# Bias rows, gate and order of the residual addition in a mixture-of-experts stage

### What is the reference?

```
def _L0_ffn_ref(x, router_w, router_b, w1, b1, w2, b2):      # x: layer-normed h
    top1 = argmax(softmax(x @ router_w + router_b))          # 8 experts
    for i in range(8):
        h = x @ w1[i] + b1[i]                                # 256 -> 2 x 1024
        a, g = split(h, 2)
        y = (a * sigmoid(g)) @ w2[i] + b2[i]                 # 1024 -> 256
        out = out + where(top1 == i, y, 0)
    return out                                               # added to h
```

### What does the change do?

The biases become rows of an fp32r tile of 128 partitions: the high part at 0 to 7, the remainder at 32 to 39, zeros elsewhere. A column of ones and zeros for each block, broadcast over 128 columns, picks the expert's rows; it is made with the block list. The bias product opens each bank, ahead of the waits for its other operands. The split runs on ScalarE and VectorE, behind the routing in their programs; the way through DRAM goes. The gate is one instruction, (tanh + 1) * a, and the factor 0.5 moves into the unit copies. The residual addition moves ahead of the second w1 subtraction. The expert's number is no longer read on TensorE.

```diff
-            sp.dma_start(bias[:, 0:B1], b1.rearrange("e (a n) -> (e a) n", n=B1)).then_inc(bias_in, 16)
-            sp.dma_start(bias[:, B1:], b2.rearrange("e (a n) -> (e a) n", n=B2)).then_inc(bias_in, 16)
...
-            sp.wait_ge(bias_split, 1)
-            for a in range(NPART):
-                sp.dma_start(b1p_dram[a].rearrange("(p n) -> p n", p=P), bias3[:, a, 0:B1]).then_inc(bias_sent, 16)
-                sp.dma_start(b2p_dram[a].rearrange("(p n) -> p n", p=P), bias3[:, a, B1:]).then_inc(bias_sent, 16)
...
+            sp.wait_ge(attn_turned, TT // 2)
+            for at in (0, LOW):
+                sp.dma_start(bias1[at:at + EXPERTS, :], b1[:, :]).then_inc(bias_in, 16)
+                sp.dma_start(bias2[at:at + EXPERTS, :], b2[:, :]).then_inc(bias_in, 16)
...
-            for a in range(NPART):
-                pool.affine_select(out=pick_f[:, :, :], in_=pick_f[:, :, :], compare_op=ALU.not_equal, fill=1.0,
...
             def products(out, x, w, stop):
...
-                        pe.matmul(out, x[a][c], w[b][c], start=(start and i == 0 and c == 0), stop=False)
+                        ins = pe.matmul(out, x[a][c], w[b][c], start=False, stop=(stop and i == 2 and c == n - 1))
+                return ins
-            def picked(e):
-                return pick[:, bass.ds(e, 1), :].rearrange("r o p -> r (o p)")
+            def picked(k):
+                return pick[:, k:k + 1].broadcast_to([P, P])
...
-                pe.wait_ge(w1_low, HALVES * k + half + 1)
                 for part in range(2):
...
-                    ins = pe.matmul(psum[:, bank, :], picked(e), b1s[:, cols:cols + HH], start=False, stop=True)
+                    pe.matmul(psum[:, bank, :], picked(k), bias_p[:, cols:cols + HH], start=True, stop=False)
+                    if part == 0:
+                        pe.wait_ge(x_low, k + 1)
+                        pe.wait_ge(w1_low, HALVES * k + half + 1)
+                    ins = products(...)
...
-            def output(e, k, half):
+            def output(k, half):
+                if half == 0:
+                    if k:
+                        pe.wait_ge(y_out, k)
+                    pe.matmul(psum[:, 6, 0:D], picked(k), bias_p[:, 2 * HID:], start=True, stop=False)
                 pe.wait_ge(u_low, HALVES * k + half + 1)
                 pe.wait_ge(w2_low, HALVES * k + half + 1)
-                if half == 0 and k:
-                    pe.wait_ge(y_out, k)
...
-                    pe.matmul(psum[:, 6, 0:D], picked(e), b2s[:, :], start=False, stop=True).then_inc(y_made, 1)
...
             for k in range(BLOCKS + 1):
                 if k < BLOCKS:
-                    e = expert_of(k)
-                    pe.wait_ge(x_low, k + 1)
-                    hidden(e, k, 0)
+                    hidden(k, 0)
...
+            act.wait_ge(bias_zero, 1)
+            act.wait_ge(bias_in, 16 * 4)
+            for at in (0, LOW):
+                act.activation(bias_p[at:at + EXPERTS, 0:2 * HID], bias1[at:at + EXPERTS, :], ACT.Copy).then_inc(bias_high, 1)
+                act.activation(bias_p[at:at + EXPERTS, 2 * HID:], bias2[at:at + EXPERTS, :], ACT.Copy).then_inc(bias_high, 1)
             act.wait_ge(experts_in, 16)
...
-            split_biases()
             for g in range(NG + 1):
                 if g < NG:
...
+            follow(dve.tensor_scalar(pick[:, :], block_f[:, 0, :], row_f[:, :], None, ALU.is_equal))
...
                 dve.wait_ge(tanh_done, n)
-                dve.tensor_scalar(eg[:, half, :], eg[:, half, :], 0.5, 0.5, ALU.mult, ALU.add).then_inc(gate_step, 1)
-                dve.wait_ge(gate_step, n)
                 if k:
                     dve.wait_ge(u_turned, n - HALVES)
-                dve.tensor_tensor(u[:, half, :], psum[:, 2 * half, :], eg[:, half, :], ALU.mult).then_inc(gated, 1)
+                dve.scalar_tensor_tensor(u[:, half, :], eg[:, half, :], 1.0, psum[:, 2 * half, :], ALU.add, ALU.mult
+                                         ).then_inc(gated, 1)
...
+            split_biases()
             dve.wait_ge(blocks_ready, 1)
...
                 units_rest(k, 0)
+                if k:
+                    rows_out(k - 1)
                 if k + 1 < BLOCKS:
                     dve.wait_ge(w1_high, HALVES * (k + 1) + 2)
                     w1_rest(e, 1)
-                if k:
-                    rows_out(k - 1)
```

More of the change, by code:

```diff
@@ L966 @@
 HC = HH // P
-B1 = EXPERTS * 2 * HID // P
-B2 = EXPERTS * D // P
 WSLOTS = 2
@@ L973 @@
 NOWHERE = 1 << 20
+LOW = 32
 def feed_forward_stage(nc, h_dram, o_dram, o_pv, rec, ident, wo_t, bo, router_w, router_b, w1, b1, w2, b2,
-                       b1p_dram, b2p_dram, xs_dram, out):
+                       xs_dram, out):
     with ExitStack() as ctx:
@@ L991, in feed_forward_stage @@
         u = sb("u", [P, HALVES, HH])
-        pick_f = u[0:NPART * EXPERTS, :, :].rearrange("r a n -> r (a n)").rearrange("r (e n) -> r e n", n=P)
         xt = [sb(f"xt{i}", [P, KC, P], F32R) for i in range(2)]
@@ L1011, in feed_forward_stage @@
         xn2t = sb("xn2t", [P, 2, KC, P])
[L1012 to L1016, removed]
+        bias2 = sb("bias2", [LOW + EXPERTS, D])
+        bias_p = sb("bias_p", [P, 2 * HID + D], F32R)
+        row_no = sb("row_no", [P, 1], I32)
+        row_f = sb("row_f", [P, 1])
+        pick = sb("pick", [P, BLOCKS], F32R)
         below_f = sb("below_f", [P, P])
@@ L1077, in feed_forward_stage @@
         bias_split = sem("bias_split")
-        bias_sent = sem("bias_sent")
-        bias_back = sem("bias_back")
+        bias_high = sem("bias_high")
+        bias_zero = sem("bias_zero")
         scattered = sem("scattered")
@@ L1095, in feed_forward_stage @@
         tanh_done = sem("tanh_done")
-        gate_step = sem("gate_step")
         gated = sem("gated")
@@ L1102, in feed_forward_stage @@
         y_sent = [sem(f"y_sent{i}") for i in range(2)]
+        bias1 = attn[0:LOW + EXPERTS, :, :].rearrange("r a n -> r (a n)")
         iota8, expert_row = floats[:, 0:EXPERTS], floats[:, EXPERTS:2 * EXPERTS]
@@ L1146, in pass_on @@
                 sp.wait_ge(experts_in, 16 * (e + 1))
-            sp.wait_ge(bias_split, 1)
-            for a in range(NPART):
-                sp.dma_start(b1p_dram[a].rearrange("(p n) -> p n", p=P), bias3[:, a, 0:B1]).then_inc(bias_sent, 16)
-                sp.dma_start(b2p_dram[a].rearrange("(p n) -> p n", p=P), bias3[:, a, B1:]).then_inc(bias_sent, 16)
-            sp.wait_ge(bias_sent, 16 * 2 * NPART)
-            sp.dma_start(b1s[:, :], b1p_dram.rearrange("a (e n) -> (a e) n", e=EXPERTS)).then_inc(bias_back, 16)
-            sp.dma_start(b2s[:, :], b2p_dram.rearrange("a (e n) -> (a e) n", e=EXPERTS)).then_inc(bias_back, 16)
+            sp.wait_ge(attn_turned, TT // 2)
+            for at in (0, LOW):
+                sp.dma_start(bias1[at:at + EXPERTS, :], b1[:, :]).then_inc(bias_in, 16)
+                sp.dma_start(bias2[at:at + EXPERTS, :], b2[:, :]).then_inc(bias_in, 16)
             for e in range(WSLOTS):
@@ L1182, in _ @@
             pool.memset(below_f[:, :], 1.0).then_inc(made, 1)
-            pool.memset(pick_f[:, :, :], 0.0).then_inc(made, 1)
             pool.memset(pad[:, :], 0.0).then_inc(made, 1)
@@ L1193, in _ @@
             pool.wait_ge(scaled2, 1)
-            pool.wait_ge(made, 10)
+            pool.wait_ge(made, 9)
             pool.iota(pad[:, 2 * D:2 * D + 1].bitcast(I32), pattern=[[1, 1]], base=NOWHERE, channel_multiplier=0
@@ L1198, in _ @@
                                pattern=[[1, P]], channel_multiplier=-1).then_inc(made, 1)
-            for a in range(NPART):
-                pool.affine_select(out=pick_f[:, :, :], in_=pick_f[:, :, :], compare_op=ALU.not_equal, fill=1.0,
-                                   base=-EXPERTS * a, pattern=[[-1, EXPERTS], [0, P]],
-                                   channel_multiplier=1).then_inc(made, 1)
-                pool.wait_ge(made, 13 + a)
+            pool.wait_ge(made, 11)
+            pool.iota(row_no[:, :], pattern=[[1, 1]], base=0, channel_multiplier=1).then_inc(made, 1)
+            pool.wait_ge(made, 12)
             pool.wait_ge(bo_in, 16)
@@ L1344, in _ @@
             rank(NG - 1)
-            pe.wait_ge(bias_back, 32)
+            pe.wait_ge(bias_split, 2)
             pe.wait_ge(blocks_ready, 1)
@@ L1356, in turn_tokens, with products @@
                 ins.then_inc(xs_turned, 1)
-            def products(out, x, w, start=True):
+            def products(out, x, w, stop):
                 pairs = ((0, 0), (1, 0), (0, 1))
@@ L1363, in products, with hidden @@
                     for c in range(n):
-                        pe.matmul(out, x[a][c], w[b][c], start=(start and i == 0 and c == 0), stop=False)
-            def picked(e):
-                return pick[:, bass.ds(e, 1), :].rearrange("r o p -> r (o p)")
-            def hidden(e, k, half):
-                pe.wait_ge(w1_low, HALVES * k + half + 1)
+                        ins = pe.matmul(out, x[a][c], w[b][c], start=False, stop=(stop and i == 2 and c == n - 1))
```

(65 more changed lines are left out.)

### Where does the old version spend its time?

How to read it: one execution, slowest core, us unless ns; L and a number is a source line. 1 busy time by engine, 2 the same in 40 slices (tenths; PEclk the granted TensorE clock), 3 DMA queues, 4 the chain that set the end, 5 groups by cost and what they waited for, 6 DMA issues and landing times. The chain is left out here.

```text
span 918.2 us, 15537 instructions
## 1 busy us (share of the span) xinstructions
PE 667.9 (73%) x5864; PEld 504.7 (55%) x5864; DVE 574.0 (63%) x922; ACT 389.8 (42%) x607; POOL 315.6 (34%) x328
## 2 busy tenths in 40 slices
PE   0026915987866899688885576089799799999994
PEld 0013414975654689566664465056566566666663
DVE  6886505777766037699911455358668578787781
ACT  0052300644433345255531244056646466666661
POOL 5202403013213410512124504334544445555554
PEclk9999766579888885799999676589989899999999
DMA  9104494115354410422213903800444234231000
GB/s 230 43 0 157 134 135 124 34 30 93 72 80 64 87 31 1 136 73 70 54 42 107 361 5 127 171 25 18 172 164 148 60 141 170 98 106 30 26 21 1
DMA packets 42049, 83.61 MB, mean 91 GB/s; under 512 B 8629, under 2 KB 28687, under 8 KB 39288
## 3 DMA queue, kind: packets, MB, share of 16 engines
q1 hardware_dynamic: 34968, 62.92, 25.3%
q0 software_dynamic: 7008, 19.69, 8.4%
HBM read 64.28 MB, written 19.23 MB: 91 GB/s over the span
## 5 line engine op out<-in xcount | busy, mean ns | idle before, releaser
L1364 PE MATMUL psum<-w1p,xt 128*128 128x512 f32 x552 | 155.7, 419 | 24.1 <-DVE xt L1668 24.1
L1661 DVE TENSOR_TENSOR w1p<-w1s,w1p 128x2048 fp32r<-128x2048 f32 x46 | 129.2, 2810 | 46.3 <-ACT w1p L1465 46.3
L1364 PEld LDWEIGHTS psum<-w1p,xt 128*128 128x128 f32 x552 | 100.8, 196 | 57.0 <-DVE xt L1668 28.2
L919 DVE TENSOR_REDUCE negm<-ps_attn 128x2 bf16<-128x512 f32 x128 | 83.3, 686 | 43.4 <-PE ps_attn L691 42.8
L1243 POOL TENSOR_TENSOR w2p<-w2s,w2p 128x1024 fp32r<-128x1024 f32 x46 | 109.4, 2378 | 0.0
L1465 ACT ACTIVATE w1p<-w1s 128x2048 fp32r (+1 forms) x46 | 88.2, 1920 | 13.6 <-DMA relay<-in_router_b 10.1
L636 POOL COPY q<-mrow 8x1024 bf16<-8x1024 bf16 x32 | 33.2, 1037 | 175.3 <-ACT mrow L842 175.2
L927 DVE TENSOR_TENSOR st<-ps_attn,st 128x512 f32<-128x512 f32 x128 | 81.7, 684 | 6.6 <-PE ps_attn L713 6.5
L689 PE MATMUL ps_attn<-k,q 96*128 96x256 bf16 x256 | 70.8, 305 | 18.0 <-DMA k<-k_scratch 17.0
L1364 PE MATMUL psum<-w2p,ut 128*128 128x256 f32 x552 | 77.0, 289 | 4.3 <-POOL w2p L1243 3.5
L848 ACT ACTIVATE st<-st 128x1024 f32<-128x1024 f32 x64 | 67.8, 1060 | 27.4 <-DVE st L927 27.4
(11 more groups left out here) (213 smaller groups left out, 1141.1 us busy)
## 6 DMA issues: line engine op xcount, KB each, us to landing
w1s<-in_w SPq DMA_DIRECT2D x8, 2048.0 KB, 7.8
k<-k_scratch SPq DMA_DIRECT2D x192, 64.0 KB, 2.3
w2s<-in_w SPq DMA_DIRECT2D x8, 1024.0 KB, 10.7
xb<-xs_scratch POOLq DMA_DIRECT2D x23, 256.5 KB, 3.0
rpv<-in_ext_v POOLq DMA_DIRECT2D x32, 128.0 KB, 2.7
q_scratch<-parts SPq DMA_DIRECT2D x8, 384.0 KB, 4.9
k_scratch<-parts SPq DMA_DIRECT2D x8, 384.0 KB, 5.2
q<-q_scratch SPq DMA_DIRECT2D x6, 512.0 KB, 17.7
```

The lines of the kernel that those rows point to most:

```text
L919: dve.tensor_reduce(negm[:, n % 2, 2 * pair:2 * pair + 2], ps[:, pair, :].rearrange("p (b k) -> p b k", b=2), AX.X, ALU.max, negate=True). ...
L1364: pe.matmul(out, x[a][c], w[b][c], start=(start and i == 0 and c == 0), stop=False)
L1661: dve.tensor_tensor(w1p[1][:, half, :, :, :], w1s[:, bass.ds(e % WSLOTS, 1), :, :].rearrange("p o c (a h n) -> p (o c) a h n", a=2, h=HALV ...
```

### How long did it take before?

| | |
|---|---|
| median of 3 runs | 916.54 us |
| profiled execution, its span | 919.82 us, 918.2 us |
| TensorE's mean granted clock | 0.867 |
| PE busy | 667.9 us (73%) |
| DVE, ACT, POOL busy | 574.0, 389.8, 315.6 us |
| w1 remainder on VectorE (L1661), 46 times | 129.2 us, mean 2810 ns |
| w2 remainder on GpSimd (L1243), 46 times | 109.4 us, mean 2378 ns |

### What happened to the run time?

Run time went down by 3.7%.

The changed kernel takes 883.8 us (median of 4 runs, 882.21 to 885.62) against 917.64 us for the kernel before in the same comparison: a ratio of 0.9625, 95% interval 0.9568 to 0.9682, or 33.8 us less. The profiled execution took 882.21 us, its span is 880.5 us.

What follows compares the result with a forecast made beforehand. TensorE, but not alone, bounds the 23-block loop, with a chain ending in the token remainder. 0.87 us a block (20 us), about 2 us from earlier loads and 3 us at the start take 916.5 to 891.5; predicted 892 us, range 882 to 905.

Steps and rivals of the forecast that it cites:

- The mis-sized term: Loop: an fp32r bias product costs what others of its width do, saving about 0.05 of 0.31 us, five times a block.
- The idle time of TensorE: Before each loop block's first product: TensorE's 0.62 us wait for the token remainder would be covered.
- Scaling out of the chain: Loop, before the gate product: removing the gate's scaling shortens the chain by about 0.45 us with its semaphore.
- The earlier addition: Loop: GpSimd sends, loads and subtracts earlier, by up to a weight subtraction's length, no longer beside VectorE's subtraction.
- The 2 us from earlier expert loads: Loop: expert loads that wait for GpSimd's second subtraction start sooner, giving about 2 us more.
- The start of the stage: TensorE's 4.5 us wait for VectorE's first residual addition, behind the bias split; moving the split frees some 3 us.
- The new copies: Copies placed where ScalarE and VectorE wait for the scattered rows; claimed to cost nothing.
- The way to slower: Loop: GpSimd's moved subtractions collide with both of VectorE's, growing one 1.4 us; 12 us more, 926 us; chance of slower 0.04.

### Why was the prediction right, and where it was not?

The forecast was 892 us, within 882 to 905, from a gain of 25 us; measured were 883.8 us and a gain of 33.8 us (ratio 0.9625, interval 0.9568 to 0.9682). The direction and the place were right: the loop over the 23 blocks, bound by TensorE and by a chain that ends close behind it, gave 28 us of the 38 between the two profiled spans. That the number came so near is in part luck: of the two terms that made up the loop's gain, one was five times too small and the other four times too large.

**The main cause.** TensorE's own work in a block fell by about 1.26 us, which is what five cheaper bias products are worth, and the chain of weight remainder, gate and token remainder became short enough to follow. A plain block, one that waits for no expert's weights, took 12.57 us, of which TensorE stood idle 0.62; it now takes 10.8 and 11.5 us in turn, with 0.08 and 0.87 us idle. So TensorE's work went from 11.95 to 10.69 us. A plain block is held by three things that lay close together: TensorE's work, that chain, and the moments at which GpSimd and VectorE meet. The change moves all three. Putting any one back alone costs more than half of the gain: bias products of 40 instead of 128 partitions, 903.8 us; the residual addition behind the second weight subtraction, 902.6 us; the gate in two instructions, 917.8 us. These losses, 20, 19 and 34 us, add up to 73 us where the change gave 34: the parts are worth so much only together. The fused gate alone in the old kernel brought 8.8 us.

**The mis-sized term: the bias product.** The prediction took its cost as the 0.31 us from its start to the next, and that of any other product as 0.265 us, a sixth of the 1.59 us that six products took ahead of it; so it forecast a saving of 0.05 us. But the product in front of the bias and the first one behind it each carried 0.10 us of its cost within these 1.59 us; the others stand 0.23 us apart. Six products followed by another of 128 rows take 1.39 us, so the old bias cost 0.51 us and the new one costs 0.24. That is up to 0.27 us on each of four banks, and 0.21 us on the output, whose 25 products went from 3.33 to 3.12 us: about 1.3 us a block where 0.25 was forecast. The cause is the number of partitions: with 40 rows instead of 128, and nothing else changed, a bank takes 2.01 instead of 1.63 us and the kernel 20 us more. The old bias, of 24 rows of bfloat16 at the end of the bank, was not itself put back. A bias in bfloat16 (885.4 us), or in bfloat16 and picked by an expert number in a register (887.3 us), both on 128 partitions, could not be told from the change. On this the Trainium skill, in "TensorE: Matmul & The Clock Gate", section "LDWEIGHTS (loading the stationary operand)", says that the row count does not matter to a weight load's time; the traces agree for the load by itself (0.18 us for 40 rows, 0.19 for 128). What the product of few rows costs the stream around it is another matter: 0.62 against 0.24 us.

**The idle time of TensorE** before a block's first product, 0.62 us, was to be covered; in one kind of block 0.08 us is left, in the other 0.87 us. Forecast for all blocks, it holds for about half of the plain ones, and in the mean only 0.15 us a block of the 0.62 was gained. The step that failed is that the 0.75 us of fusing and of a bias product ahead of the wait would cover it: TensorE's work shrank by more than was forecast, so the chain was again what it waited for. With bias products of 40 partitions, that is with more work on TensorE, this wait is 4.0 us in the whole loop; in the changed kernel it is 19.1.

**Scaling out of the chain.** Forecast as 0.45 us a block, from a scaling of 0.42 us. That was its time undisturbed. In the new order it meets GpSimd: put back, it took 1.35 us in the mean and up to 3.80 us, ending 0.3 us behind GpSimd's subtraction where it ran into it. So fusing did not just save the instruction; it removed the one that the rest of the change would have made slow. The Trainium skill, in "SBUF — State Buffer", section "Who interferes with whom", says that `tensor_scalar` can enter a mode that shares a port pair with GpSimd, where whichever of the two comes second is fully blocked, while an instruction with at most one input in SBUF outside those modes does not contend; the traces agree, with 3.65 us for a scaling that started during a send of GpSimd's and 0.67 to 0.69 us for every fused gate, which reads its other input from PSUM.

**The earlier addition.** It was to let GpSimd's second weight subtraction start earlier and so no longer run beside VectorE's. That missed: the two still overlap, by 0.94 to 1.78 us, and the mean of VectorE's subtraction fell only from 2.83 to 2.73 us. GpSimd's send, which stands ahead of its subtraction, now runs beside VectorE's second subtraction and takes 2.66 instead of 1.12 us, which takes back some 1.5 us of the earlier start. Without the move the kernel takes 18.8 us more, but more than half of that is a wait that the prediction did not have: TensorE then stands 11.4 us in all, not 0.9, waiting for the addition itself before it may start the next output. VectorE's subtraction took up to 4.91 us there. The 2 us from earlier expert loads did not come either: ScalarE waited 17.2 us for weights, not 10.1 as before the change. With the addition late it waited 21.0 us, so the move did help the loads within the new kernel; why they are awaited longer than before is not shown.

**The start of the stage** was given 3 us; from the stage's start to the loop the trace shows 99.9 us before and 96.1 us after, so 3.8 us, and TensorE's wait of 4.5 us for the first residual addition is gone. No run took this part alone. The new copies were to cost nothing; but beside VectorE's subtraction of the bias (2.28 us) GpSimd's last but one scatter of rows took 2.40 us where those ahead of it took 0.97, and the last two together took 4.75 us, not 4.08 as before.

The way to slower that the prediction named, GpSimd's moved work colliding with VectorE's weight subtractions, did not come: the sum of the subtractions fell a little, from 124.7 to 120.2 us in the loop. A collision of another kind came with the scaling put back: there the scaling grew, and the kernel took 917.8 us.

The sum in short: a plain block was to gain 0.62 us from the covered wait and 0.25 from the bias products, 0.87 us; it gained 0.15 and 1.26, about 1.4 us. An estimate from that, 1.4 us in each of 22 blocks, is 31 us, and the loop gave 28; the rest lies in the blocks that wait for an expert's weights.

### What carries over to other kernels?

Read the price of an instruction in a pipelined stream from the start of one group to the start of the next, with and without it, not from its own row: its neighbours may pay for it. Where two limits lie close to each other, 0.62 us in a block of 12.57 here, a part's worth depends on the others, so put each part back alone before it is called small. When an engine's work moves, look at which other engine's instructions it now meets.

### What did the runs show of the hardware that was not expected?

- A product of 40 partitions among products of 128 (fp32r) cost 0.62 us: 0.42 us from its start to the next one's, and 0.10 us each on the product in front and on the first one behind; 0.36 us passed between the end of the weight load in front and its own. With 128 rows, of which 112 are zeros, it cost 0.24 us, and 0.22 in bfloat16.
- VectorE's subtraction with both inputs in SBUF grew by nearly the time for which GpSimd's still ran: 2.29 us alone, 3.10, 3.92 and 4.46 us when it started 0.94, 1.78 and 2.32 us before GpSimd's ended.
- GpSimd's indirect send took 1.04 us where VectorE ran an instruction that reads PSUM, or waited, and 2.66 us in the mean beside that subtraction.
